# Masking attention scores with a POOL subtraction in place of a penalty product on TensorE

### What is the reference?

```python
Q = (layernorm(x) @ Wq + bq)      # 128 rows, 16 heads, rank 32
K = (ctx @ Wk + bk)               # 12544 rows, 16 heads, rank 32
V = (ctx @ Wv + bv)               # 16 heads of 16 columns
scores = Q @ K.T / sqrt(32) + pos_bias            # for each head
kth = top_k(scores, 32)[..., -1:]
attn = softmax(where(scores >= kth, scores, -inf))
x = x + (attn @ V) @ Wo + bo
x = x + state_space_layer(layernorm(x))
x = x + feed_forward(layernorm(x))
```

### What was edited?

The penalty tile goes out of use. VectorE writes, in fp32 and into the tile that is to be shifted, whether a score lies below the threshold (1 or 0) plus the row's top score; POOL subtracts the score from it in place (two operands read, where one was before), and the exponential is taken with a scale of -128. Queries and the position bias are divided by 128 beforehand, so that 1 is a penalty of 128. TensorE now transposes only. The mask of a pair is written one pair ahead, that of a head's first pair in the head before. A tile's scores are searched in three pieces of about 299 columns instead of four of 224, with a new distribution over the tiles. The function `added` always returns False, so that its branches are never taken.

```diff
--- before.py
+++ after.py
@@ -40,14 +40,15 @@
 TW = TC * P
 HW = TW // 2
 NT = S_LEN // TW
+NSUB = 3
 SUB = HW // 2
-NSUB = TW // SUB
+CUT = tuple(-(-TW * j // NSUB) for j in range(NSUB + 1))
 G = H * R // P
 NPART = 2
 RP = R * NPART
 KR = RP + R
 TURN_G = 2
-BIG = 32768.0
+SCALE = 128.0
 KRING = 7
 QUAD = 32
 NQ = P // QUAD
@@ -58,7 +59,7 @@
 F1 = 1024
 NEG = -3.0e38
 EPS = 1e-5
-LINKS = 11
+LINKS = 12
 VLOAD_T = 10
 FLAG_T = 9
 
...
@@ -681,11 +688,17 @@
 
             def shift_tile(hB, par, t):
                 m = hB * NT + t
-                pool.wait_ge(s_msk, m + 1)
-                pool.wait_ge(s_t1, m + 1)
-                pool.nop(nofuse=True)
-                nc.gpsimd.tensor_scalar(shifted[:, slot(par, t), :], scores2[:, par, t * TW:(t + 1) * TW], 1.0,
-                                        nbias[:, par:par + 1], ALU.mult, ALU.add).then_inc(s_y, 1)
+                dst, src = shifted[:, slot(par, t), :], scores2[:, par, t * TW:(t + 1) * TW]
+                if added(t):
+                    if t == 0:
+                        pool.wait_ge(s_thr, hB + 1)
+                    pool.wait_ge(s_t1, m + 1)
+                    pool.nop(nofuse=True)
+                    nc.gpsimd.tensor_scalar(dst, src, 1.0, nbias[:, par:par + 1], ALU.mult, ALU.add).then_inc(s_y, 1)
+                else:
+                    pool.wait_ge(s_msk, m + 1)
+                    pool.nop(nofuse=True)
+                    nc.gpsimd.tensor_tensor(out=dst, in0=dst, in1=src, op=ALU.subtract).then_inc(s_y, 1)
 
             with pool.Fori(0, H // 2) as i:
                 for par in range(2):
@@ -765,6 +778,7 @@
                 act.wait_ge(s_mm, n + 1)
                 if not (isinstance(hA, int) and hA < 2):
                     act.wait_ge(s_y, n - 2 * NT + 1)
+                    act.wait_ge(s_msk, n - 2 * NT + 1)
                 elif t == 0 and par == 0:
                     act.wait_ge(s_vm, TC * (NT + 1))
                 elif par == 0 and (t + 1) * TW > parts_at and t * TW <= parts_at:
@@ -781,7 +795,8 @@
                 m = hB * NT + t
                 act.wait_ge(s_pv, m + 1)
                 act.wait_ge(s_t1, m + 5)
-                nc.scalar.activation(pt[:, t % 2, :], turned(t)[:, 0:TW], ACT.Exp).then_inc(s_e0, 1)
+                nc.scalar.activation(pt[:, t % 2, :], turned(t)[:, 0:TW], ACT.Exp,
+                                     scale=SCALE if added(t) else -SCALE).then_inc(s_e0, 1)
 
             def head(hB, hA, par):
                 for t in range(NT):
@@ -913,10 +928,11 @@
                 pe.wait_ge(s_e0, m + 1)
                 for c in range(TC):
                     cols = slice(c * P, (c + 1) * P)
-                    nc.tensor.matmul(turned(t)[:, cols], shifted[:, n, cols], ident[:, :], is_transpose=True,
-                                     start=True, stop=False)
-                    last = nc.tensor.matmul(turned(t)[:, cols], pen[:, n, cols], ident_b[:, :], start=False,
-                                            stop=True)
+                    last = nc.tensor.matmul(turned(t)[:, cols], shifted[:, n, cols], ident[:, :], is_transpose=True,
+                                            start=True, stop=not added(t))
+                    if added(t):
+                        last = nc.tensor.matmul(turned(t)[:, cols], pen[:, n, cols], ident_b[:, :], start=False,
+                                                stop=True)
                 last.then_inc(s_t1, 1)
 
             def weigh(hB, par, t):
@@ -1006,10 +1022,11 @@
 
             def take_queries():
                 dve.wait_ge(s_bq, 32)
+                link(nc.vector.tensor_scalar(pos[:, :], pos[:, :], 1.0 / SCALE, None, ALU.mult))
                 dve.wait_ge(s_qm, 1)
                 for g in range(G):
                     link(nc.vector.tensor_scalar(qf[:, g * P:(g + 1) * P], psO[:, g * P:(g + 1) * P], bq[:, g:g + 1],
-                                                 1.0 / math.sqrt(R), ALU.add, ALU.mult))
+                                                 1.0 / (SCALE * math.sqrt(R)), ALU.add, ALU.mult))
                 dve.sem_inc(s_qt, 1)
 
             def query_parts():
@@ -1074,9 +1091,14 @@
 
                 n = slot(par, t)
                 dve.wait_ge(s_t1, hB * NT + t + 2)
-                nc.vector.tensor_scalar(pen[:, n:n + 2, :].rearrange("p a n -> p (a n)"),
-                                        scores2[:, par, t * TW:(t + 2) * TW], thr[:, par:par + 1], -BIG, ALU.is_lt,
-                                        ALU.mult).then_inc(s_msk, 2)
+                src = scores2[:, par, t * TW:(t + 2) * TW]
+                if added(t):
+                    nc.vector.tensor_scalar(pen[:, n:n + 2, :].rearrange("p a n -> p (a n)"), src,
+                                            thr[:, par:par + 1], -1.0, ALU.is_lt, ALU.mult).then_inc(s_msk, 2)
+                else:
+                    nc.vector.tensor_scalar(shifted[:, n:n + 2, :].rearrange("p a n -> p (a n)"), src,
+                                            thr[:, par:par + 1], rowtop[:, par:par + 1], ALU.is_lt,
+                                            ALU.add).then_inc(s_msk, 2)
 
             def take_candidates(hA, par, first, count):
 
@@ -1085,7 +1107,8 @@
                         dve.wait_ge(s_cp, hA * NT + i // NSUB + 1)
                         dve.nop(nofuse=True)
                     nc.vector.max(cand[:, par, 8 * i:8 * i + 8],
-                                  scores2[:, par, i * SUB:(i + 1) * SUB]).then_inc(s_max, 1)
+                                  scores2[:, par, (i // NSUB) * TW + CUT[i % NSUB]:(i // NSUB) * TW + CUT[i % NSUB + 1]])\
+                        .then_inc(s_max, 1)
 
             def threshold_steps(hT, par):
 
@@ -1136,10 +1159,13 @@
                     dve.wait_ge(s_lk, hT * LINKS + step[0])
                     if not (isinstance(hT, int) and hT < 2):
                         dve.wait_ge(s_y, (hT - 1) * NT)
-                    assert step[0] == LINKS - 1, step[0]
+                    assert step[0] == LINKS - 2, step[0]
+                    nc.vector.tensor_tensor(out=rowtop[:, par:par + 1], in0=rowmax[:, 0:1], in1=pcol,
+                                            op=ALU.subtract).then_inc(s_lk, 1)
                     nc.vector.tensor_tensor(out=nbias[:, par:par + 1], in0=pcol, in1=rowmax[:, 0:1],
                                             op=ALU.subtract).then_inc(s_lk, 1)
                     dve.wait_ge(s_lk, (hT + 1) * LINKS)
+                    dve.sem_inc(s_thr, 1)
 
                 steps = [bound]
                 for r in range(TOPK // 8):
...
@@ -1184,18 +1210,18 @@
             def head(hB, hA, hT, par):
 
 
-                plan = (0, 4, 3, 4, 3, 4, 3, 4, 3, 5, 4, 5, 4, 6) if hB is not None else (0,) + (NSUB,) * (NT - 1)
+                plan = (0, 3, 2, 3, 2, 3, 2, 3, 3, 3, 3, 4, 4, 4) if hB is not None else (0,) + (NSUB,) * (NT - 1)
                 assert sum(plan) == (NT - 1) * NSUB
                 steps, read_flag, finish = threshold_steps(hT, 1 - par) if hT is not None else ([], None, None)
                 for t in range(NT):
                     if hB is not None:
-                        if t % 2 == 0:
-                            penalty_pair(hB, par, t)
+                        if t % 2 == 0 and t + 2 < NT:
+                            penalty_pair(hB, par, t + 2)
                     if t > 0 and hA is not None:
                         take_candidates(hA, par, sum(plan[1:t]), plan[t])
                     elif t == 0 and hT is not None:
                         take_candidates(hT, 1 - par, (NT - 1) * NSUB, NSUB)
-                    if hB is not None and t == 1:
+                    if hB is not None and t == 3:
                         take_output(hB, 1 - par)
                     if t < len(steps):
                         steps[t]()
@@ -1203,6 +1229,8 @@
                         read_flag()
                     if hT is not None and t == FLAG_T + 2:
                         finish()
+                    if hT is not None and t == NT - 2:
+                        penalty_pair(hT, 1 - par, 0)
 
             head(None, 0, None, 0)
             head(None, 1, 0, 1)
```

More of the change, by code:

```diff
@@ L122, in perceiver_block @@
         nbias = sb("nbias", [P, 2])
+        rowtop = sb("rowtop", [P, 2])
         thr = sb("thr", [P, 2])
@@ L262, in perceiver_block @@
         s_lk = sem("threshold_chain")
+        s_thr = sem("threshold_ready")
         s_fl = sem("flag_ready")
@@ L292, in slot, with added @@
             return (t + 2 * par) % 4
+        def added(t):
+            return False
         def turned(t):
@@ L1173, in general_threshold @@
                 cnt[0] = 0
-                with dve.Fori(0, NT * NSUB) as i:
+                with dve.Fori(0, S_LEN // SUB) as i:
                     fold(scores2[:, par, bass.ds(i * SUB, SUB)])
```

### Where does the old version spend its time?

How to read it: one execution, slowest core, us unless ns; L and a number is a source line. 1 busy time by engine, 2 the same in 40 slices (tenths; PEclk the granted TensorE clock), 3 DMA queues, 4 the chain that set the end, 5 groups by cost and what they waited for, 6 DMA issues and landing times.

```text
span 962.5 us, 24825 instructions
## 1 busy us (share of the span) xinstructions
PE 835.0 (87%) x8596; PEld 666.3 (69%) x8596; DVE 666.6 (69%) x1569; ACT 502.3 (52%) x563; POOL 248.0 (26%) x239
## 2 busy tenths in 40 slices
PE   5999999998744699999899799899899999998347
PEld 4899999997522477677577577577677677777336
DVE  3555555554466788888788788688689788732675
ACT  3333333332344477777676676677677777543210
POOL 2000000000000244334344344344244344456300
PEclk9999999999855699999999999999899999999659
DMA  5789999999978356556456456466466564420000
GB/s 186 270 283 375 357 345 345 352 309 367 324 191 234 100 147 175 170 151 179 140 162 182 136 167 178 120 176 183 112 184 178 146 176 131 120 86 2 0 0 7
DMA packets 100469, 179.21 MB, mean 186 GB/s; under 512 B 14336, under 2 KB 61696, under 8 KB 100384
## 3 DMA queue, kind: packets, MB, share of 16 engines
q1 hardware_dynamic: 99040, 177.79, 59.3%
q10 hardware_dynamic: 1344, 0.14, 0.1%
HBM read 110.91 MB, written 66.98 MB: 185 GB/s over the span
## 4 chain that ended last, share of the span: by engine, by line
PE 78%; DVE 7%; issue 5%; ACT 4%; DMA 2%; SPq 2%; POOL 1%; DVEq 0%; POOLq 0%; ACTq 0%
PE psA L845 12%; PE psA L905 12%; PE psT L916 11%; PE psA L916 11%; PE psO L930 6%; PE psM L930 6%; PE psT L918 4%; PE psA L918 4%; ACT scores L777 3%; PE psO L862 3%; PE psM L862 3%; PE psT L834 2%; DMA scores<-in_ctx 2%; PE psA L391 1%; DVE pen L1077 1%
## 5 line engine op out<-in xcount | busy, mean ns | idle before, releaser
L687 POOL TENSOR_SCALAR shifted<-scores,nbias 128x896 f32<-128x896 f32 x224 | 226.0, 1020 | 649.0 <-DVE pen L1077 591.8
L1087 DVE MAX8 cand<-scores 128x8 f32<-128x224 f32 x896 | 291.2, 381 | 60.8 <-ACT scores L777 59.9
L777 ACT ACTIVATE scores<-psA 128x896 f32<-128x896 f32 x224 | 205.1, 916 | 57.2 <-PE psA L905 35.7
L905 PE MATMUL psA<-kring,qcur 96*128 96x448 f32 x448 | 160.4, 442 | 34.2 <-ACT scores L777 32.6
L916 PE MATMUL psT<-ident,shifted 128*128 128x128 f32 x784 | 154.0, 288 | 38.5 <-issue 35.3
L916 PEld LDWEIGHTS psT<-ident,shifted 128*128 128x128 f32 x784 | 112.2, 143 | 69.5 <-issue 58.0
L916 PE MATMUL psA<-ident,shifted 128*128 128x128 f32 x784 | 153.3, 287 | 0.0
L845 PE MATMUL psA<-ctx_split,wkv_split 128*128 128x448 f32 x672 | 150.1, 373 | 0.0
L784 ACT ACTIVATE pt<-psT 128x896 f32<-128x896 f32 x112 | 102.8, 918 | 88.8 <-PE psT L918 88.8
L784 ACT ACTIVATE pt<-psA 128x896 f32<-128x896 f32 x112 | 102.8, 918 | 81.5 <-PE psA L918 81.5
L1077 DVE TENSOR_SCALAR pen<-scores,thr 128x1792 bf16<-128x1792 f32 x112 | 129.3, 1155 | 21.2 <-PE psA L918 18.7
(11 more groups left out here) (131 smaller groups left out, 682.0 us busy)
## 6 DMA issues: line engine op xcount, KB each, us to landing
key_rows<-scores SPq DMA_DIRECT2D x56, 896.0 KB, 7.5
kring<-key_rows SPq DMA_DIRECT2D x224, 224.0 KB, 3.2
kring<-key_rows SPq DMA_DIRECT2D x224, 112.0 KB, 3.0
value_rows<-scores SPq DMA_DIRECT2D x14, 1024.0 KB, 7.9
vhead<-value_rows SPq DMA_DIRECT2D x16, 896.0 KB, 6.1
scores<-in_ctx SPq DMA_DIRECT2D x14, 896.0 KB, 10.5
w_tail<-in_L_attn_W_in SPq DMA_DIRECT2D x1, 1024.0 KB, 5.5
scores<-in_L_ffn_k SPq DMA_DIRECT2D x1, 1024.0 KB, 10.3
```

The lines of the kernel that those rows point to most:

```text
L687: nc.gpsimd.tensor_scalar(shifted[:, slot(par, t), :], scores2[:, par, t * TW:(t + 1) * TW], 1.0, nbias[:, par:par + 1], ALU.mult, ALU.add ...
L777: nc.scalar.activation(scores2[:, par, t * TW:(t + 1) * TW].rearrange("p (a n) -> p a n", a=2), psA[0][:, :, 0:HW], ACT.Copy).then_inc(s_c ...
L905: last = nc.tensor.matmul(psA[0][:, a_, 0:HW], qcur[0:KR, par, :].bitcast(F32R), cols, start=True, stop=True)
L1087: nc.vector.max(cand[:, par, 8 * i:8 * i + 8], scores2[:, par, i * SUB:(i + 1) * SUB]).then_inc(s_max, 1)
```

### How fast was the old version?

| | before |
|---|---|
| time, median of 3 runs | 962.8 us (961.99 to 963.32) |
| profiled execution: its time, its span | 964.3 us, 962.5 us |
| TensorE matmul busy | 835.0 us (87%) |
| VectorE busy | 666.6 us (69%) |
| ScalarE busy | 502.3 us (52%) |
| POOL busy | 248.0 us (26%) |
| mean granted TensorE clock | 0.931 |

### What happened to the run time?

Run time went up by 4.3%.

The changed kernel takes 1006.2 us (median of 4 runs, 999.7 to 1017.3) against 962.7 us: a ratio of 1.043, 95% interval 1.038 to 1.048. It is slower by 43.5 us. The execution whose profile follows is the slow one of the four, 1017.3 us at a granted TensorE clock of 0.890 (0.903 to 0.909 in the other three, median 1005.9 us, from which the ratio is taken), so kernels are compared by medians, and this profile by what lies inside it.

What follows compares the result with a forecast made beforehand. The prediction took POOL's two-operand subtraction as the limit, about 2.23 us a tile with the handover. Saving 0.39 us on each of 196 tiles, 77 us, and nothing on the last 28, gave 886 us, range 860 to 925.

Steps and rivals of the forecast that it cites:

- TensorE falls to about 1.95 us a tile: TensorE in the attention stretch: without 560 penalty products 0.4 us a tile goes, from 2.32 to about 1.95 us.
- Three searches cost VectorE no more than four, and the mask pass takes its 1.14 us also in fp32: VectorE: three searches read the same columns as four, and the mask pass stays at 1.14 us when writing fp32.
- POOL's subtraction takes 2.17 us, scaled from another two-operand pass by columns and by the shift's overhead: POOL: 4.07 us for 2048 columns scales to 1.78 for 896; the shift's factor 1.22 makes it 2.17 us.
- So POOL sets a pace of 2.23 us a tile, and the 196 tiles save 0.39 us each: Tiles with scores beside them: POOL limits at about 2.23 us with the handover; 196 tiles save 0.39 us each, 77 us.
- VectorE keeps about 2.0 us a tile beside POOL, its one-column operations included: VectorE in the attention stretch: busy about 2.0 us a tile after the change, where it was 2.11.
- The last two heads, 28 tiles, already run near 2.2 us a tile and gain nothing: End of the kernel: the last 28 tiles already run near 2.2 us each, so they save nothing.
- It ends slower if POOL is held up by the mask, 2.74 us a tile and about 1000 us: POOL's pass held up during VectorE's mask, 0.57 us a tile: 2.74 us for 224 tiles, about 1000 us; slower given 0.07.

### Why was the prediction wrong?

The forecast was 886 us (860 to 925); 1006.2 us was measured. The main cause: POOL's two-operand subtraction takes 2.09 us a tile, and VectorE's mask pass cannot run while it does. The two engines take turns at about 5.26 us a pair of tiles, 2.63 us a tile, which is what a tile took before; with the one-column operations of VectorE that also wait for POOL, and the stall between heads, it comes to 2.73. With the mask pass replaced by a search of about its undisturbed length, 1.15 us, which POOL does not hold up, the kernel took 945.8 us, less than the 963 us of the kernel before. With POOL's pass cut to one operand, 1.02 us, it took 853.9 us, although mask and shift still exclude each other. With either one taken away the kernel is below its old time; the long pass together with the exclusion of the mask makes the loss. From the first pass of POOL to the last copy of scores the profiled execution of the changed kernel, some 11 us above its median, lost 33.6 us (535.5 for 501.9), and in the last two heads 18.0.

The steps of the forecast, one by one:

- *TensorE falls to about 1.95 us a tile.* Right: in the run with the one-operand pass, at a granted clock of 1.00 in the stretch from 500 to 710 us, it was busy 1.99 us a tile (198.5 us for 100 tiles). In the changed kernel it was 2.16 (166.1 / 77) at a clock of 0.94.
- *Three searches cost VectorE no more than four, and the mask pass takes its 1.14 us also in fp32.* Right for the searches, and for the mask when POOL is idle: its shortest pass was 1.19 us. In the changed kernel it took 2.0 us on average and up to 3.13, and VectorE was busy 2.57 us a tile (197.74 / 77) and not 2.0.
- *POOL's subtraction takes 2.17 us, scaled from another two-operand pass by columns and by the shift's overhead.* The size was right: 2.09 us undisturbed, 2.18 on average.
- *So POOL sets a pace of 2.23 us a tile, and the 196 tiles save 0.39 us each.* This step failed: a tile took 2.73 us. It took the busiest engine's own time as the pace, as if the mask of the next pair could be written beside the subtraction. That is just what moving the masks a pair ahead asks for, and the trace shows it failing: a mask pass issued at 383.00 us, while POOL worked until 384.60, ended at 385.56, 0.96 us after POOL; behind the next mask, which ended at 390.82, POOL went on after 0.14 us. With the search of 1.15 us in the mask's place the kernel was 60 us faster than the changed one. Of those, some 36 go with the time that VectorE loses: with a search of 2.01 us, as long as the held-up mask, the kernel took 981.9 us, and with the one of 1.15 us 945.8.
- *VectorE keeps about 2.0 us a tile beside POOL, its one-column operations included.* The forecast put any wait of theirs at nothing, and this failed too: with the 1.15 us search in the mask's place the 945.8 us are still 60 above the forecast, at 2.47 us a tile. In that run two one-column operations in the chain that finds a head's threshold, each with two inputs, waited for POOL's passes: they took 4.20 and 1.68 us on average, where 0.14 to 0.15 was enough before POOL's first pass. Together they filled 35.3 of 210 us on an engine that was 94% busy (197.15 of 210). No run takes this wait away and keeps the long subtraction, so how much of the 60 us is its part stays open.
- *The last two heads, 28 tiles, already run near 2.2 us a tile and gain nothing.* Also wrong: from the last copy of scores to POOL's last pass it took 55.5 us before, 1.98 us a tile, and 73.5 us after, 2.62 us a tile. That is again the single file of about 5.2 us a pair. With the short search in the mask's place the stretch took 59.3 us (808.1 to 867.4).
- *It ends slower if POOL is held up by the mask, 2.74 us a tile and about 1000 us.* This is close to what came, 2.73 us a tile, and slower was given a chance of 0.07. It had POOL and the mask in single file, and so nearly the right sum (0.57 us a tile for the mask, where 0.96 + 0.14 us a pair, 0.55 a tile, was measured). But it had POOL's pass stretched by the mask. POOL's median pass, 2.09 us, is no longer than alone; it is the mask that waits in VectorE, and POOL stands idle for it. That the 2.74 agrees to 0.01 is partly luck: the two one-column waits and the stall between heads are not in it, and its subtraction was taken 0.08 us too long.

The trace of the kernel before had the warning. The views of the mask's line (L1077) and the shift's (L687) give minimum, median and maximum in ns:

```profile
L1077 DVE TENSOR_SCALAR pen<-scores,thr x112: 1132/1136/1901, 321.0 to 877.5; 128x1792 bf16<-128x1792 f32 x112
...
L687 POOL TENSOR_SCALAR shifted<-scores,nbias x224: 1005/1012/1880, 322.4 to 879.8; 128x896 f32<-128x896 f32 x112
```

Both passes are regular to a few ns at the median, and yet some last up to 0.77 and 0.87 us longer, somewhat less than the other's pass. They met in the last two heads: from 824 to 882 us the means are 1272 and 1072 ns. The means of 1137 and 1012 ns that the forecast used, from 500 to 710 us, do not show it, since there POOL idled for the mask of its own pair.

The Trainium skill, page "SBUF — State Buffer", section "Who interferes with whom", says that VectorE and GpSimd (POOL here) share a port pair under an exclusive lock: a VectorE pass in a two-port mode, which `tensor_scalar` can enter, or one with two SBUF inputs beside a GpSimd pass that reads SBUF, contends with the GpSimd pass, and one of the two is blocked for the other's whole instruction. The trace agrees on both points: the mask pass, a `tensor_scalar`, waits to POOL's end, and the one-column two-input operation on `rowmax` takes 1.66 us beside POOL and 0.14 us where POOL is idle. In which mode the mask pass ran no trace shows. By that rule and these rows the path would have been 2 x 2.09 + 0.96 = 5.14 us a pair or more, 2.57 us a tile (an estimate), and the forecast about the time of before.

The rest of the change is a gain: with only the subtraction undone, so that TensorE adds the penalty again and POOL shifts without waiting for a mask, but masks are a pair ahead and searches three a tile, the kernel took 938.1 us (ratio 0.974). The subtraction costs 68 us against that.

### What carries over to other kernels?

Before moving a pass to POOL, or letting VectorE work beside it, ask whether the two can run at the same time; if not, add their durations along one line and compare that sum, not the busier engine, with the pace of the rest. Do so for the small operations too: here one of a single column cost VectorE as much as one or two of POOL's passes. Look at the maximum of a group beside its median: passes that are sometimes longer by the length of another engine's pass show an exclusion that a new order may bring out everywhere. Taking a wait away between two such engines only moves it into their instructions, where it shows as busy time.

### What was not expected of the hardware?

- One-column operations of VectorE with two inputs wait for POOL: the one that forms a head's row maximum (L1158) took 1.62 us on average beside the subtraction, and 0.14 us in the run with POOL's one-operand pass, where at 522.02 us it met an idle POOL. With the search in the mask's place another of the same chain, a comparison, waited for two passes of POOL that followed each other without a gap (4.07 us at the median, 4.85 at most). POOL's length thus also enters the chain that finds a head's threshold.
- The search (MAX8) does not wait: 1.15 us for 960 columns and 2.01 us for 1,792, in runs where POOL was busy 82% (172.68 of 210 us) or 77% (161.15) of the stretch.
- Busy time can be waiting: VectorE counted as 94% busy in the changed kernel, while some 0.8 us of each mask pass was time behind POOL (2.0 us against 1.19).
- A two-operand pass on POOL cost 2.09 us for 896 fp32 columns where a one-operand pass cost 1.02, so the pass with a second operand took twice as long here. The Trainium skill, page "GPSIMD Engine Reference", section "Elementwise — side-by-side cycle accounting", states 4497 ns for 2,048 fp32 columns of a two-operand pass on GpSimd, an estimate of 2.20 ns a column. The 2.34 ns a column here (2094 / 896) is a little more.
